# A vision-transformer block: products of P's first part ahead of the wait for its second, and a gate contracted over 128 partitions

## What was changed

`pv` waits for the first part of P (a new semaphore that ScalarE raises), issues the two products of `o1` that read it, and only then waits for the second part. `g_sb` and `hcols` get 128 partitions in place of 64; the added ones hold zeros. Ten positions in the order differ by up to 0.353, among them `norm_mm` 2, which passes a `score`.

```diff
-    "apply1": (-24.349, -23.907, -23.102, -22.902),
+    "apply1": (-24.574, -23.907, -23.102, -22.902),
-    "norm_mm": (-19.373, -17.793, -17.152, -16.872),
+    "norm_mm": (-19.373, -18.062, -16.902, -16.872),
-    "max_rows": (18.809, 41.548),
+    "max_rows": (18.456, 41.548),
-    "wo_mm": (58.605, 58.751),
+    "wo_mm": (58.550, 58.751),
...
-        hcols = sb("hcols", [4 * HEADS, 4, 2 * P], F32R)
+        hcols = sb("hcols", [P, 4, 2 * P], F32R)
-        g_sb = sb("g_sb", [4 * HEADS, QCOLS], F32R)
+        g_sb = sb("g_sb", [P, QCOLS], F32R)
-        hcolsf = th[0:4 * HEADS, :, 0:2 * P]
+        hcolsf = th[:, :, 0:2 * P]
+        zerosf = cn[:, 1, 0:QCOLS]
...
-                wait_freed(pe, "st", n, p)
+                pe.wait_ge(s_e1, SLOTS * p + n + 1)
                 if hh == 0:
                     wait_free(pe, "o", g, p)
...
+                pe.matmul(o1, p1[:, w, TOK:PWIDE], near, start=True, stop=False, skip_group_check=True)
+                pe.matmul(o1, p1[0:TAIL, w, 0:P], far, start=False, stop=False, skip_group_check=True)
+                wait_freed(pe, "st", n, p)
+                pe.matmul(o1, p2[0:TAIL, w, 0:P], far, start=False, stop=False, skip_group_check=True)
+                pe.matmul(o1, p2[:, w, TOK:PWIDE], near, start=False, stop=True, skip_group_check=True)
                 pe.matmul(o0, p1[:, w, TAIL:TOK], near, start=True, stop=False, skip_group_check=True)
-                pe.matmul(o0, p2[:, w, TAIL:TOK], near, start=False, stop=True, skip_group_check=True)
-                pe.matmul(o1, p1[:, w, TOK:PWIDE], near, start=True, stop=False, skip_group_check=True)
-                pe.matmul(o1, p2[:, w, TOK:PWIDE], near, start=False, stop=False, skip_group_check=True)
-                pe.matmul(o1, p1[0:TAIL, w, 0:P], far, start=False, stop=False, skip_group_check=True)
-                pe.matmul(o1, p2[0:TAIL, w, 0:P], far, start=False, stop=True, skip_group_check=True).then_inc(s_pv, 1)
+                pe.matmul(o0, p2[:, w, TAIL:TOK], near, start=False, stop=True, skip_group_check=True).then_inc(s_pv, 1)
...
-                act.activation(p1[:, (SLOTS * p + n) % 3, 0:PCOLS], psum_of("st", n, p)[:, 0:PCOLS], ACT.Exp)
+                act.activation(p1[:, (SLOTS * p + n) % 3, 0:PCOLS], psum_of("st", n, p)[:, 0:PCOLS], ACT.Exp).then_inc(s_e1, 1)
...
+            dve.memset(zerosf, 0.0).then_inc(s_zero, 1)
+            dve.wait_ge(s_zero, 2)
+            dve.tensor_copy(g_sb[:, :], zerosf)
...
-                pool.tensor_tensor(g_sb[:, :], nwr, r2, ALU.mult).then_inc(s_rn, 1)
+                pool.tensor_tensor(g_sb[0:4 * HEADS, :], nwr, r2, ALU.mult).then_inc(s_rn, 1)
...
-    head_cols = np.zeros((4 * HEADS, 4, 2 * P), f)
+    head_cols = np.zeros((P, 4, 2 * P), f)
```

More of the change, by code:

```diff
@@ L163 @@
         47.875, 48.341, 49.077, 49.198, 50.262, 52.705, 53.018, 53.041),
[1 row of a table removed]
-    "o_div": (30.097, 36.409, 37.313, 43.610, 45.062, 49.244, 50.890, 57.980),
[1 row of a table added]
+    "o_div": (30.097, 36.409, 37.313, 43.477, 45.062, 49.244, 50.890, 57.980),
     "ot_mm": (51.005, 55.314),
     "ot_out": (50.793, 56.615),
-    "wo_mm": (58.605, 58.751),
+    "wo_mm": (58.550, 58.751),
     "residual": (58.899, 59.180),
     "turn2_mm": (60.102, 60.510),
-    "turn2_out": (60.644, 61.150),
+    "turn2_out": (60.644, 61.139),
     "stats2": (60.694, 61.024),
@@ L335, in program @@
         s_m1, s_m2, s_m3, s_mrow = sem("max_part1"), sem("max_part2"), sem("max_part3"), sem("max_rows_in")
-        s_p1, s_pv = sem("exponentials"), sem("pv_done")
+        s_e1, s_p1, s_pv = sem("exponentials_part1"), sem("exponentials"), sem("pv_done")
         s_rd, s_ot = sem("denominators_inverted"), sem("heads_divided")
```

## The computation

```python
def _L0_attn_ref(x, Wq, Wk, Wv, Wo, q_scale, k_scale):      # 64 images, 197 tokens, 16 heads of 16
    q, k, v = silu(x @ Wq.T), silu(x @ Wk.T), silu(x @ Wv.T)  # then split by heads
    r_q, r_k = norm(q), norm(k)                               # over a head's 16 features
    q_dir, k_dir = q / (r_q + EPS), k / (r_k + EPS)
    scores = einsum('bhnd,bhmd->bhnm', q_dir, k_dir) * (r_q * sq) * (swapaxes(r_k) * sk)
    probs = softmax(where(tril, scores, -inf))
    return einsum('bhnm,bhmd->bhnd', probs, v).reshape(B, N, D) @ Wo.T

h = concatenate([cls, patches(x) @ W.T + b])
h = h + attention(layernorm(h))
h = h + spikes(square(relu(layernorm(h) @ W_fc.T)) @ W_proj.T)   # five threshold steps, mean
```

## Where the time went without the edit

| what | us |
|---|---|
| time, median of 3 runs (lowest to highest) | 2160.96 (2159.35 to 2167.76) |
| the profiled execution's own time | 2169.69 |
| its span, first to last instruction | 2167.8 |
| TensorE matmuls (PE) busy | 2029.6 (94%) |
| TensorE weight loads (PEld) busy | 1553.3 (72%) |
| VectorE (DVE) busy | 1813.6 (84%) |
| ScalarE (ACT) busy | 1456.3 (67%) |
| GpSimd (POOL) busy | 1049.8 (48%) |
| share of TensorE in the chain that ended last | 78% |
| mean granted TensorE clock, share of full speed | 0.966 |

### Its profile

The page is one execution under the profiler, slowest core; times in us unless marked ns, Lnnn a source line. Parts: engine busy times, 40 slices in busy tenths (PEclk is TensorE's granted clock), DMA queues, the critical chain, the costliest instruction groups (busy, mean ns, idle before and its releaser), DMA issues.

```text
span 2167.8 us, 54998 instructions
## 1 busy us (share of the span) xinstructions
PE 2029.6 (94%) x18304; PEld 1553.3 (72%) x18304; DVE 1813.6 (84%) x7360; ACT 1456.3 (67%) x4001; POOL 1049.8 (48%) x2374
## 2 busy tenths in 40 slices
PE   4789999999999999999999999999999999999886
PEld 3567777777777777777777777777777777777664
DVE  4578888888888888888888888888888888888873
ACT  2367767677766767777666777766777666677651
POOL 1434554455455545545455554544554544555421
PEclk7679999999999999999999999999999999999998
DMA  3222221122222212222111222211222221121200
GB/s 131 79 58 69 77 77 54 42 69 68 76 77 60 60 47 66 76 77 77 54 54 58 66 77 76 77 54 38 69 71 76 77 57 52 58 66 54 54 10 15
DMA packets 74504, 138.34 MB, mean 64 GB/s; under 512 B 14576, under 2 KB 65392, under 8 KB 70000
## 3 DMA queue, kind: packets, MB, share of 16 engines
q1 hardware_dynamic: 74224, 134.82, 21.2%
HBM read 43.20 MB, written 12.91 MB: 26 GB/s over the span
## 4 chain that ended last, share of the span: by engine, by line
PE 78%; DVE 13%; ACT 4%; issue 3%; POOL 1%; DMA 0%; SPq 0%; ACTq 0%; DVEq 0%
PE bankD L622 15%; PE bankD L440 12%; PE bankD L595 5%; PE bankT L554 4%; PE bankD L610 4%; PE bankT L552 3%; PE bankS L531 3%; PE bankD L611 3%; PE bankD L612 3%; PE bankD L484 3%; DVE p L863 2%; PE bankD L485 2%; PE bankD L486 2%; DVE st L809 2%; PE bankT L550 2%
## 5 line engine op out<-in xcount | busy, mean ns | idle before, releaser
L745 ACT ACTIVATE p<-bankT 128x266 f16<-128x266 f32 x1024 | 394.7, 390 | 389.1 <-PE bankT L554 365.8
L863 DVE TENSOR_TENSOR p<-bankT,p 128x266 f16<-128x266 f32 x1024 | 417.3, 425 | 67.5 <-ACT bankT L748 64.1
L852 DVE CUSTOM_DVE_ANT_0 bankS<-bankS,rowmask 128x197 f32<-128x197 f32 x1024 | 409.2, 400 | 0.0
L748 ACT ACTIVATE bankT<-bankT 128x266 f32<-128x266 f32 x1024 | 390.1, 388 | 0.0
L622 PE MATMUL bankD<-hs,wproj 128*128 128x394 f32 x1024 | 373.7, 498 | 0.0
L1009 POOL TENSOR_TENSOR hs<-rr 128x394 f32<-128x394 f32 x256 | 213.6, 844 | 206.3 <-ACT rr L763 206.2
L848 DVE CUSTOM_DVE_ANT_0 bankS<-bankS,rowmask 69x69 f32<-69x69 f32 x1024 | 237.5, 232 | 90.1 <-PE bankS L531 78.5
L440 PE MATMUL bankD<-x_sb,wtok 128*128 128x392 f32 x768 | 289.6, 509 | 8.7 <-DMA btok<-b_tok 8.7
L554 PE MATMUL bankT<-keymask,eyeb 128*128 128x197 bf16 x1024 | 257.1, 252 | 0.0
L552 PE MATMUL bankT<-qst,kst 99*128 99x197 bf16 x1024 | 256.0, 251 | 0.0
L622 PEld LDWEIGHTS bankD<-hs,wproj 128*128 128x128 f32 x1024 | 180.3, 190 | 92.2
(11 more groups left out here) (130 smaller groups left out, 6322.6 us busy)
## 6 DMA issues: line engine op xcount, KB each, us to landing
qst<-part SPq DMA_DIRECT2D x192, 197.0 KB, 3.3
kst<-part SPq DMA_DIRECT2D x192, 197.0 KB, 2.9
x_sb<-x_t SPq DMA_DIRECT2D x32, 1176.0 KB, 5.4
out_t<-rr SPq DMA_DIRECT2D x32, 394.0 KB, 3.3
qst<-mp SPq DMA_DIRECT2D x192, 6.2 KB, 1.9
hs<-w_fc SPq DMA_DIRECT2D x1, 1024.0 KB, 10.0
wproj<-w_proj SPq DMA_DIRECT2D x1, 1024.0 KB, 11.8
wtok<-w_tok SPq DMA_DIRECT2D x1, 768.0 KB, 4.3
```

The lines of the kernel that those rows point to most:

```text
L745: act.activation(p1[:, (SLOTS * p + n) % 3, 0:PCOLS], psum_of("st", n, p)[:, 0:PCOLS], ACT.Exp)
L748: act.activation(psum_of("st", n, p)[:, 0:PCOLS], psum_of("st", n, p)[:, 0:PCOLS], ACT.Exp).then_inc(s_p1, 1)
L852: dve.tensor_tensor_reduce(out=tail, in0=tail, in1=rowmask[:, TAIL:PCOLS], scale=1.0, scalar=2 * NEG, op0=ALU.add, op1=ALU.max, accum_out= ...
L863: dve.tensor_tensor(p2[:, (SLOTS * p + n) % 3, 0:PCOLS], psum_of("st", n, p)[:, 0:PCOLS], p1[:, (SLOTS * p + n) % 3, 0:PCOLS], ALU.subtrac ...
```

## Expected

TensorE, busy for 94% of the span, was taken to bound the kernel. 2161 - 2 (early PV products) - 6 (wider gate) = 2153 us, said as 2154 for a longer setup; 8 times in 10 between 2142 and 2165.

## On the chip

Faster: a run takes 0.58% less time than it did.

| | before | changed |
|---|---|---|
| time, median (lowest to highest) | 2160.96 us (2159.15 to 2167.76), 5 runs | 2150.23 us (2149.22 to 2150.42), 5 runs |
| ratio, 95% interval | | 0.9942 (0.9925 to 0.996) |
| profiled execution's own time; its span | 2169.69; 2167.8 us | 2150.23; 2148.4 us |

The changed kernel is faster by 0.6%. Lines of its page: TensorE's busy time, its granted clock in 40 slices, and the chain by engine.

The account below looks back on a forecast made before the run.

Parts of the forecast that it names:

- TensorE bounds the kernel, so what shortens its stream shows.: TensorE is busy 94% of the span; shortening its in-order stream shows in the end, shortening other engines' idle time does not.
- The gate's products lose about 0.09 us a pair of products to the half-filled array: Gate over 128 partitions: half of a 0.18 us difference per two products is the partial array; 8.6 us, taken as 6.
- the step that counted three savings as kept: Of four pairs of gate products, one stands before a wait for the transposed output and saves nothing: 3 x 0.09 x 32.
- The early PV products save 2 us, in waits that the kernel before had.: Two PV products move ahead of the wait for P's second part: 30 waits x 0.06 us, about 2 us over the span.
- The new wait for the first part: At PV: nearly always met already, as the same engine writes P's first part before the second; counted as nothing.
- The new order brings nothing.: Order on TensorE: little more than one norm product moved behind a score; counted as nothing.
- The way to the other side, 1024 added waits at 5 ns each.: Strongest opposite case: gate gains nothing, added waits cost 5 ns each on TensorE's queue, giving 2164 us; no own chance given.
- A longer setup costs about 1 us.: Setup with more constants: the reason for saying 2154 us where the sum gave 2153.

## Review

### Why the prediction was right in its time and wrong in half of its sum

The kernel went from 2160.96 to 2150.23 us (0.9942, 0.9925 to 0.996). The prediction said 2154, between 2142 and 2165. The time lies in the range; the terms behind it are not the ones that it named.

**The main cause is the gate over 128 partitions: with it alone the kernel took 2153.84 us beside 2163.52 of before. By an estimate, about half of that came with a higher granted clock of TensorE, and next to nothing from shorter pairs.** The pair of images took 63.35 us against 63.38 (28 pairs make 0.8 us). But the granted mean clock was 0.973 in all five timed executions, against 0.964 to 0.972 in 23 of before; in the profiled execution none of the 28 steady pairs had a 3.4 us stretch at half clock (six in before, 1.67 us each), and the fill, the time up to the second pair's output projection, took 227.3 us in place of 233.2. The clock isn't all of it. At a mean clock of 0.972, four executions of before took 2158.43 to 2159.29 us, and two with the gate over 96 partitions, which takes the same time as 128 (2154.14 us), 2153.81 and 2154.34. Some 4.5 us are there at an equal clock, and the rest of the 9.7 us is the estimate for the clock's part; where those 4.5 us lie, in the fill or behind the last steady pair, no run separates. The second cause is the pair's own time with all parts together, 63.18 us in place of 63.38: the early PV products let the wider gate's saving stand.

- *TensorE bounds the kernel, so what shortens its stream shows.* Held: 93% busy and 78% of the chain after as before.
- *The gate's products lose about 0.09 us a pair of products to the half-filled array (there are four such pairs of products for each pair of images); three of the four keep it: 8.6 us, taken as 6.* The gap is there: a gate product over 64 partitions followed the score ahead of it by 0.18 us, over 128 or 96 by 0.03. The Trainium skill ("TensorEngine Tiling (Array Packing)", section "Key Properties") says that a change of tiling mode drains TensorE; the trace agrees, if a contraction over 64 counts as such a mode. But the step that counted three savings as kept failed. With the wider gate alone, the first four products gave 0.14 of their 0.15 us back at once, at PV's wait for P's second part; the next two ended at a wait that grew from 0.85 to 1.02 us, as predicted; the last two gave theirs back at the score and the products that make V behind them. The pair of images kept 0.03 us. In the changed kernel the first four products, two of the four pairs, kept theirs: from the score ahead of them to PV behind them 0.62 us in place of 0.80, nearly all of the 0.19 us by which the pair of images got shorter.
- *The early PV products save 2 us, in waits that the kernel before had.* The number was near for another reason. The 30 waits that it counted, 11.3 us in all, are those of weight loads, and 29 of them ended while an earlier product was still running, so TensorE didn't stand idle there. With PV's new order alone nothing was gained (1.001, 0.9994 to 1.0026). On top of the wider gate it gave 3.7 us (2153.84 to 2150.18), because the wait that it removes is one that the earlier gate makes: a pair went from 63.35 to 63.23 us. The new wait for the first part cost nothing that shows, as predicted, but not because one engine writes both parts: ScalarE writes the first, and VectorE the second behind it.
- *The new order brings nothing.* Held for the changed kernel (2150.18 us without it, 2150.23 with it). Alone it was 0.9984 (0.9974 to 0.9994), so not quite nothing.
- *The way to the other side, 1024 added waits at 5 ns each.* No row gave that price. With PV's new order alone, which adds these waits, the pair took 63.40 us in place of 63.38: 0.02 us over 32 waits, about 1 ns each.
- *A longer setup costs about 1 us.* Nothing of the kind showed in the end; the fill became shorter by 7.1 us in the profiled executions.
- *The clock* stood in no term of the sum, though the page before shows a clock of 7, 6 and 7 tenths of full speed in the first three of 40 slices. That is the step that was missing. The wait for the transposed output, which the prediction used only to cancel a saving, is also where the clock fell: all six stretches began 1.6 to 1.8 us behind the end of that wait, within 0.3 us of the first output-projection product. With six small products put into that idle time, the gate left on 64 partitions, all of them were gone from the 28 pairs of the one execution profiled (1775.70 us in place of 1785.60), but the kernel's time hardly moved (2160.04 us beside 2161.87), so that the idle time is their cause is not shown.

What stays open: why the wider gate, which leaves that idle time no shorter (0.85 to 1.02 us), takes the half-clock stretches away. Open too is how much of the shorter fill is the change's own. In one profiled execution each, the kernels with the gate over 64 partitions had fills of 228.7 to 235.1 us and those with a wider one 225.4 to 228.7; the 228.7 us with 64 came with the new order alone, and filling the idle time didn't shorten the fill (235.1 us).

### What to carry to other kernels

A contraction over 64 partitions between others over 96 or 128 had a gap here on both sides (0.15 us ahead of it, 0.09 behind), which zero rows up to 96 took away. Before a saving on a bound engine is counted, look at what the next instruction waits for: here one part of the change was worth nothing without the other. And compare the granted clock of several executions before giving the difference of two traces to the instructions: here the traces lie 19.5 us apart and the medians 11, as the traced execution of before had a mean clock of 0.966 where others of the same kernel reached 0.972.

### What the runs showed of the hardware

- A gate product started 0.179 us (median) behind the score ahead of it when it contracted over 64 partitions, 0.029 us with 96 and 128. The weight loads themselves took as long: 186 ns over 64 partitions, 190 over 96 and 128. The Trainium skill ("TensorE: Matmul & The Clock Gate", section "LDWEIGHTS (loading the stationary operand)") says that a load's time goes by its columns, not by the contraction; the trace agrees.
- The granted clock fell from 2.4 to 1.2 GHz for 3.4 us in a kernel that keeps TensorE busy for 94% of its span, behind an idle time of only 0.85 us; the 3.40 us ahead of one fall held 2.43 us of busy time.
- With the gate alone on 128 partitions, where PV's wait for P's second part was met only as TensorE came to it, PV's first weight load stood 0.22 us behind the end of the VectorE instruction that met it (1236.70 to 1236.92), with a second wait in the queue between. In the changed kernel, where two products stand ahead of that wait, the third one's load came 0.13 us behind it, and without idle time.
